# Where attention batches and statistics are placed in an eight-core attention and feed-forward kernel

## The edit

- Statistics: four 128-token tiles in each of the blocks 1 to 13, and a `stats_rows` after every second block (seven calls of it here for three before). The first loads of attention's K and V rings come after block 14 for block 12.
- Weights for `merge`: a w1/w2 item counts 6 for 10; the h2 items from 100 on and the first 24 w3 items of a tile, beside which the next tile's chain is laid, count 3 for 8. The total of 256 batches for a tile is the same, so h1 and the first 92 items of h2 get more of them.
- The copies of y for the second layer norm come two items later and not one.
- The last tile (`end`): its eight pieces of x are loaded together at its first Wo item into buffers that lie where attention's K and V rings were; y stays on chip, is neither stored nor loaded again, and the result is formed in its place.

```diff
@@ -189,6 +189,7 @@
         self.lnm = [P(f"lnm{i}", QT, F32, b + 152 + 2 * i) for i in range(2)]
         self.lnr = [P(f"lnr{i}", QT, F32, b + 156 + 2 * i) for i in range(2)]
         self.rsx = P("rsx", QT, F32, b + 154)
+        self.xs = [P(f"xs{i}", QT, F32, b + (64 if i < 4 else 136) + 2 * i) for i in range(NCD)]
         self.qst8 = [P(f"qst8_{i}", QT, BF16, 12 + i) for i in range(8)]
 
         ps = lambda n, c: self.ctx.enter_context(nc.psum_tensor(n, [128, c], F32))
@@ -759,6 +760,21 @@
         A = lambda c: self.asq[:, c * 1024: c * 1024 + 512]
         SQ = lambda c: self.asq[:, c * 1024 + 512: c * 1024 + 1024]
 
+        xt_of = {}
+        end = q == NQT - 1
+        xs = (lambda c: self.xs[c]) if end else (lambda c: self.io[c % 4])
+
+        def load_all():
+            for c in range(NCD):
+                xt_of[c] = self.dma("sy", self.xs[c][:], self.xT[q, :, c * QT:(c + 1) * QT],
+                                    f"ld_{'kv'[c // 4]}{c % 4}", self.kr_free[c % 4] + self.vr_free[c % 4])
+
+        def load(c):
+            if c < NCD and not end:
+                i = c % 4
+                xt_of[c] = self.dma("sy", self.io[i][:], self.xT[q, :, c * QT:(c + 1) * QT], f"ld_i{i}",
+                                    self.io_free[i])
+
         def wo_item(oc):
             assert self.n_norm == NCD * (q + 1), (q, self.n_norm)
             blk = (q, WO0 + oc // 4)
@@ -771,6 +787,8 @@
                                  self.obuf[:, ic * QT:(ic + 1) * QT], start=(ic == 0), stop=(ic == NCD - 1))
                 return i
             t = E("pe", mm, ww + self.ob_ok + fw)
+            if oc == 0 and end:
+                load_all()
             if oc % 4 == 3:
                 self.w_done(blk)
             def out():
@@ -783,14 +801,6 @@
                 self.ob_free = [t]
         for oc in range(NCD):
             items.append(Item(8, lambda oc=oc: wo_item(oc), (q, WO0 + oc // 4), oc % 4 == 3))
-        xt_of = {}
-
-        def load(c):
-            if c < NCD:
-                i = c % 4
-                xt_of[c] = self.dma("sy", self.io[i][:], self.xT[q, :, c * QT:(c + 1) * QT], f"ld_i{i}",
-                                    self.io_free[i])
-
         items += self.ln_items(A, SQ, lambda: self.a_ok, 0, 1, lambda: [load(c) for c in range(4)])
 
         def y_item(c):
@@ -803,12 +813,12 @@
             y = self.y1[:, c * QT:(c + 1) * QT]
             d = E("dve", lambda e: e.tensor_sub(tt[:], A(c), self.lnm[0][:]), self.ln_ok[0] + tw)
             d = E("dve", lambda e: e.tensor_mul(tt[:], tt[:], self.lnr[0][:]), [d])
-            d = E("dve", lambda e: e.tensor_add(y, tt[:], self.io[i][:]), [d, xt] + self.ln_pe)
+            d = E("dve", lambda e: e.tensor_add(y, tt[:], xs(c)[:]), [d, xt] + self.ln_pe)
             self.t_free[ts] = [d]
             self.io_free[i] = [d]
             self.mr_free[0] = [d]
             load(c + 4)
-            self.y_st = self.dma("sy", self.y1_sc[q, c], y, "st_y", [d])
+            self.y_st = d if end else self.dma("sy", self.y1_sc[q, c], y, "st_y", [d])
 
             def copies():
                 a = self.act(self.y1b[:, c * QT:(c + 1) * QT], y, AF.Copy, [d] + self.w12_pe)
@@ -816,7 +826,7 @@
                 self.y_ok[c] = [a]
             if c == 0:
                 self.y_ok = {}
-            self.put_off(1, copies)
+            self.put_off(2, copies)
         for c in range(NCD):
             items.append(Item(3, lambda c=c: y_item(c)))
 
@@ -880,7 +890,7 @@
             self.give(bb, [d])
             self.fb1_tok[oc] = [d]
             self.w12_pe = [toks[1]]
-        return [Item(10, lambda oc=oc: item(oc), (q, W12_0 + oc // 2), oc % 2 == 1) for oc in range(NCH)]
+        return [Item(6, lambda oc=oc: item(oc), (q, W12_0 + oc // 2), oc % 2 == 1) for oc in range(NCH)]
 
     def h_items(self, q, which):
         E = self.emit
@@ -995,10 +1006,11 @@
             tt = self.tmp[ts]
             d = E("dve", lambda e: e.tensor_sub(tt[:], F(c), self.lnm[1][:]), self.ln_ok[1] + tw)
             d = E("dve", lambda e: e.tensor_mul(tt[:], tt[:], self.lnr[1][:]), [d])
-            d = E("dve", lambda e: e.tensor_add(self.io[i][:], tt[:], self.io[i][:]), [d, yt_of[c]])
+            y = self.y1[:, c * QT:(c + 1) * QT] if end else self.io[i][:]
+            d = E("dve", lambda e: e.tensor_add(y, tt[:], y), [d] + ([] if end else [yt_of[c]]))
             self.t_free[ts] = [d]
             self.mr_free[1] = [d]
-            self.io_free[i] = [self.dma("sy", self.out[q, c], self.io[i][:], f"st_o{i}", [d])]
+            self.io_free[i] = [self.dma("sy", self.out[q, c], y, f"st_o{i}", [d])]
             self.fin_w = [d] + self.ln_pe
         for c in range(NCD):
             items.append(Item(3, lambda c=c: item(c)))
@@ -1036,7 +1048,8 @@
         self.w_ok = {}
         self.start()
         self.acc_w = self.w_ok["wv"] + self.w_ok["wq"]
-        spans = {1: (2, 12, 28), 3: (4, 28, 44), 7: (4, 44, 64)}
+        spans = {b: (2, 4 + 4 * (b + 1), 4 + 4 * (b + 3)) for b in range(1, 13, 2)}
+        spans[13] = (1, 60, 64)
         todo = []
         for b in range(1, NBLK):
             items = self.proj_items(b)
@@ -1057,7 +1070,7 @@
                     out += st[lo:hi]
                 items = out
             self.merge(items, self.att0_block(b - 1), 16)
-            if b == 12:
+            if b == 14:
                 self.chunks = list(self.chunk_order())
                 self.kvn, self.kv_tok, self.q_tok = {"k": 0, "v": 0}, {}, {}
                 self.kr_free = [self.rfree[0] + self.rfree[1] for _ in range(4)]
@@ -1085,6 +1098,8 @@
             wo, ln_a, ys, ln_b, ls = self.parts(chain[q + 1])
             cur += h2[:92]
             spans.append(cur)
+            for it in h2[100:] + w3[:24]:
+                it.w = 3
             cur = h2[92:100] + wo[:4] + h2[100:104] + wo[4:] + h2[104:112] + ln_a
             cur += self.mix(h2[112:], ys, 2) + w3[:3] + ln_b + self.mix(w3[3:22], ls, 2) + w3[22:]
         spans.append(cur)
```

## What the kernel has to compute

```python
def attention(x):                      # x: [2, 8192, 1024], 16 heads of 64
    q, k, v = proj(Wq), proj(Wk), proj(Wv)
    w = sigmoid(einsum('bhqd,bhkd->bhqk', q, k) * 64 ** -0.5)
    w = w / (w.sum(-1, keepdims=True) + 1e-6)
    return einsum('bhqk,bhkd->bhqd', w, v) @ Wo.T      # heads put together again

def ffn(x):                            # 1024 -> 4096 -> 4096 -> 4096 -> 1024
    h = silu(tlin(x, w1, s1)) * tlin(x, w2, s2)
    h = gelu(tlin(h, h1, hs1), approximate=False)
    h = gelu(tlin(h, h2, hs2), approximate=False)
    return tlin(h, w3, s3)                             # tlin(x, w, s) = (x @ w.T) * s

x = x + layernorm(attention(layernorm(x)))
x = x + layernorm(ffn(layernorm(x)))
```

## Where the time went without the edit

| what | value |
|---|---|
| median of 3 runs | 4653.88 us (4653.61 to 4921.45) |
| the profiled execution, its own time | 4651.71 us |
| span of its slowest core (core 5) | 4650.1 us |
| spans of all cores | 4638.5 to 4650.1 us |
| mean granted TensorE clock | 0.984 to 0.986 of full speed |
| TensorE busy (matmuls) | 4417.4 us, 95% |
| VectorE busy | 3158.0 us, 68% |
| ScalarE busy | 2875.2 us, 62% |
| the chain that ended last | TensorE 84%, VectorE 7%, ScalarE 4% |

### Its profile

One profiled execution on the slowest core, in us unless ns is written; L12 is line 12 of the kernel. 1 busy time (PEld: TensorE's weight loads), 2 busy tenths in 40 slices (PEclk: granted clock), 3 DMA queues, 4 the chain that ended last, 5 costly groups with the idle time before them and its releaser, 6 DMA issues.

```text
span 4650.1 us, 66489 instructions; the slowest of 8 cores (4638.5 to 4650.1 us)
## 1 busy us (share of the span) xinstructions
PE 4417.4 (95%) x23032; PEld 1622.8 (35%) x23032; DVE 3158.0 (68%) x3209; ACT 2875.2 (62%) x3154; POOL 200.2 (4%) x385
## 2 busy tenths in 40 slices
PE   6999999978999999989999999898999998999997
PEld 2333333323333333323333333233333333444443
DVE  4767776656888888788877777888877773330111
ACT  2667777766677777765677777675677774212221
POOL 0000000000000000000000000000000000000000
PEclk8999999989999999999999999999999999999999
DMA  7433333345666666757766666577666667798885
GB/s 205 134 95 104 107 93 76 74 109 102 132 139 135 136 136 138 143 123 145 148 140 140 138 138 138 133 146 145 139 140 138 138 136 151 146 182 154 152 152 124
DMA packets 180483, 621.00 MB, mean 134 GB/s; under 512 B 17472, under 2 KB 56512, under 8 KB 130240
## 3 DMA queue, kind: packets, MB, share of 16 engines
q0 software_dynamic: 54432, 396.39, 47.4%
q1 hardware_dynamic: 125728, 220.38, 16.5%
HBM read 959.58 MB, written 53.48 MB: 218 GB/s over the span
## 4 chain that ended last, share of the span: by engine, by line
PE 84%; DVE 7%; ACT 4%; issue 3%; DMA 2%; DVEq 0%; ACTq 0%; SPq 0%; POOLq 0%
PE psF L902 36%; PE psS L444 11%; PE psO L462 10%; PE psF L861 8%; PE psF L338 5%; PE psF L357 5%; PE psF L953 5%; ACT wtil L77 2%; DVE acc L500 1%; PE psF L468 1%; DVE acc L501 1%; PE psF L395 1%; PE psF L770 1%; PE psF L719 1%; DMA wring<-wb 1%
## 5 line engine op out<-in xcount | busy, mean ns | idle before, releaser
L77 ACT ACTIVATE wtil<-psS,rk 128x1024 bf16<-128x1024 f32 x2048 | 2163.7, 1112 | 806.0 <-PE psS L444 738.7
L902 PE MATMUL psF<-fb,wring 128*128 128x512 bf16 x8192 | 1877.1, 380 | 2.0 <-ACT fb L77 1.3
L902 PEld LDWEIGHTS psF<-fb,wring 128*128 128x128 bf16 x8192 | 753.3, 98 | 1078.3 <-issue 254.4
L500 DVE TENSOR_TENSOR acc<-acc,wtil 128x1024 f32<-128x1024 f32 x722 | 884.7, 1225 | 249.0 <-ACT wtil L77 191.1
L501 DVE TENSOR_TENSOR acc<-acc,wtil 128x1024 f32<-128x1024 f32 x722 | 884.6, 1225 | 77.0 <-DVE acc L500 1.4
L444 PE MATMUL psS<-qring,kring 64*128 64x512 bf16 x3072 | 480.8, 384 | 83.0 <-ACT wtil L77 82.6
L918 DVE SCALAR_TENSOR_TENSOR tmp<-tmp,psF 128x512 f32<-128x512 f32 x256 | 174.8, 683 | 491.3 <-ACT tmp L77 491.3
L462 PE MATMUL psO<-wtil,vring 128*64 128x512 bf16 x3072 | 485.8, 394 | 0.3 <-DVE oacc L564 0.3
L861 PE MATMUL psF<-ln,wring 128*128 128x512 bf16 x2048 | 461.3, 381 | 9.7 <-DVE tmp L872 9.2
L77 ACT ACTIVATE tmp<-psF,he 128x512 f32<-128x512 f32 x256 | 176.4, 689 | 333.9 <-PE psF L902 333.9
L74 POOL DMA_DIRECT2D wring<-wb x360 | 189.9, 528 | 3495.1 <-PE psS L444 2276.7
(11 more groups left out here) (108 smaller groups left out, 2352.0 us busy)
## 6 DMA issues: line engine op xcount, KB each, us to landing
wring<-wb POOLq DMA_DIRECT2D x360, 1024.0 KB, 9.3
kring<-K_sc SPq DMA_DIRECT2D x192, 256.0 KB, 5.1
vring<-V_sc SPq DMA_DIRECT2D x192, 256.0 KB, 6.7
xrb<-xr SPq DMA_DIRECT2D x64, 512.0 KB, 3.9
xTb<-xT POOLq DMA_DIRECT2D x18, 1024.0 KB, 11.1
K_sc<-kblk SPq DMA_DIRECT2D x16, 1024.0 KB, 5.1
V_sc<-vblk SPq DMA_DIRECT2D x16, 1024.0 KB, 13.1
io<-xT SPq DMA_DIRECT2D x32, 256.0 KB, 9.0
```

The source lines that it names most:

```text
L77: return self.emit("act", lambda e: e.activation(out, in_, func, **more), waits)
L500: d = E("dve", lambda e: e.tensor_tensor(dst, dst, wt[:, 0:1024], ALU.add), [sig[0]] + self.now("dve"))
L902: i = e.matmul(self.psF[bk][:], wt[:, ic * 128:(ic + 1) * 128], src[:, ic * QT:(ic + 1) * QT], start=(ic == 0), stop=(ic == NCH - 1))
```

## On the chip

The edit saved 1.2% of the run time.

| | before | after |
|---|---|---|
| median of 7 runs each | 4921.45 us (4653.61 to 5351.97) | 4996.94 us (4595.01 to 5339.51) |
| executions with no die disturbed | 4653.61 to 4654.07 us | 4595.01 and 4596.24 us |
| ratio after / before of those | | 0.9875, 95% interval 0.9846 to 0.9904 |
| the profiled execution, its own time | 4651.71 us | 4595.01 us |
| span of its slowest core | 4650.1 us (core 5) | 4593.5 us (core 1) |

In 5 of the 7 executions of the changed kernel the cores of one die ran at a mean granted clock of 0.82 to 0.95 while those of the other took 4585 to 4597 us at 0.99, and 4 of the 7 of the kernel before were longer too, for which the forecast had no term and which puts both medians outside its range whatever the kernel, so all that follows is of the other executions or of a core of the other die. The change makes the kernel about 58 us, 1.25%, faster.

What follows compares the result with a forecast made beforehand. The prediction took TensorE to bound the kernel and summed 45 us idle, 10 us clock and 3 us last tile, less 5 us new waits, to 53 us less: 4600 us, 8 times in 10 between 4555 and 4648.

Steps and rivals of the forecast that it cites:

- the moved batches: Chains and w1/w2: fewer attention batches there give back 45 us idle and 10 us clock, less 5 us new waits.
- 45 of idle time: Chain and w1/w2 stretches where batches are taken out: 45 of some 70 us of TensorE's idle time come back.
- 10 of clock: Same chain and w1/w2 stretches: 10 of 20 us lost to TensorE's low granted clock come back.
- 5 of new waits: h1 and h2, which receive the batches: VectorE goes from 88 to about 93 of 100 us, charged 5 us.
- Main cause: Chain and w1/w2: their own work holds up ScalarE and VectorE, so TensorE's score matmuls wait for sigmoids; fewer batches loosen that.
- The 110.3 us of waits for sigmoids: Total of score matmuls' waits for the sigmoid before them, nearly all such waits, laid to the chains and w1/w2.
- 20 us for the clock of two tiles: Chain and w1/w2 stretches: about 13 us lost to low clock in one, some 20 us with the next tile's.
- 13% more batches: h1 and h2 of the two tiles after the first: their share of batches rises by about 13%, from the weights.
- the last tile's residual is nil to 5 us: Last tile: closing chain has no transfer, only TensorE and then VectorE's operations, so gain is nil to 5 us; 3 us counted.
- the even statistics ... nil: K and V blocks: blocks 1 and 2 relieved, but four more groups add logarithm and exponential on ScalarE; net nil.
- The rival: h1 and h2: VectorE falls behind in bursts, idle time only moves, statistics groups stall blocks; about 4670 us, no separate chance given.
- Its second part: Statistics blocks: the new groups stall block after block; part of the about 4670 us case, no separate size or chance.

## Looking back

### Why the prediction was right in the sum and wrong in two terms

- **Time, direction, range.** It forecast 4600 us within 4555 to 4648, 53 us less than before; the changed kernel took 4595.01 and 4596.24 us, 58 us less, 0.9875 of before (0.9846 to 0.9904). That the two are so near is partly luck. For the moved batches it had 50 us (45 of idle time, 10 of clock, 5 of new waits off) and they brought 45 on the median core; for the last tile it had 3 and it brought 15; the later copies of y, some 8 us, it did not price; and the statistics, put at nothing, cost 13.
- **Main cause, as forecast.** TensorE bounds the kernel, and attention batches beside the chains (Wo, two layer norms and y) and beside w1/w2 made it wait for sigmoids. With both kinds of weights put back the changed kernel took 4635.41 us for 4595: the moved batches are 40 us of the 58. In tile 1 TensorE's idle time fell from 17.5 to 11.0 us in the chain and from 13.2 to 6.6 us beside w1/w2, and rose only from 2.9 to 4.2 us in h1 and h2. The split was off: the prediction had 45 us of idle time and 10 us of clock coming back, and between the kernels with and without the weights it is 30.5 and 17 us over the three tiles. The 5 us for new waits in h1 and h2 were not there: TensorE idles 10.2 us in the three of them with the moved batches and 10.8 without. The larger part belongs to w1/w2: with its weight alone back the time was 4622 to 4626 us, with the chain's alone back 4605 us.
- **Three readings that were off and did no harm.** The 110.3 us of waits for sigmoids that it laid to the chains and w1/w2 hold 28.8 us of K and V. It took 20 us for the clock of two tiles after reading 13 us in one; the stretches of the trace have 20.4. It had h1 and h2 of the later tiles take 13% more batches; by the score matmuls, four a batch, tile 1 took 193 for 167, 15% more.
- **Later copies of y: not priced.** Over the three tiles the changed kernel with both kinds of weights put back is 8 us shorter than the kernel before. That is left for the copies by difference; it was not tried by itself.
- **The step that failed first: "the last tile's residual is nil to 5 us".** It is some 15 us: the stretch from Wo to w1/w2 of that tile fell from 139.1 to 124.3 us, and with the last tile treated as the others the changed kernel took 4612.89 and 4613.41 us, 17.5 us more. The prediction read the chain of waits at the kernel's end, after 4380 us, where there is no transfer, and took it for the whole last tile. The loads mattered 450 us earlier, between Wo and w1/w2, where the window of 3900 to 4000 us showed TensorE busy 87 us at a clock of 0.95. There TensorE stood 10.8 us for the last square of y, VectorE having waited for x, whose loads landed a median of 16.0 us after their issue, next to the stores of y. With the last tile as the others in the changed kernel they landed after 20.7 us; with the same ring of buffers but y not stored, after 11.2 us, and that kernel took 4598.53 and 4599.67 us. So the stores of y next to the loads were the cost, and keeping y on chip is worth some 14 us. Loading all of x ahead adds the 3 to 4 us that remain, which is as much as executions of one kernel differ; whether it would have been enough by itself was not tried.
- **The step that failed second: "the even statistics ... nil".** They cost 12.6 us. The prediction counted the engines' work, which is the same. What counts is that a statistics item has the weight 1: four of them in a block make the division in `merge` place two batches side by side four times, and TensorE waits some 1.4 us each time for sigmoids. Such a block takes 56.4 us, one with five items or nine 51.8 us, one with none mostly 50.2 us. Spreading them evenly made five blocks of four items out of three. With the weight 0 and all else as in the changed kernel, the time was 4559.43 and 4560.39 us, 35 us less. Blocks 1 and 2, which were to be relieved, took 64.6 and 51.8 us before and 64.9 and 51.8 after. The logarithms and exponentials were rightly put at nothing: TensorE waits behind them once in either kernel, 1.8 and 1.7 us.
- **The rival, that the waits only move into h1 and h2, fell.** TensorE idles 4.2 and 3.9 us there in tiles 1 and 2, for 3.3 before, with VectorE busy 538.6 of 635.0 us in tile 1. Its second part, new groups of statistics that stall block after block, has the place right, but it is the weight of the items that stalls the blocks and not the groups.

The account by stretches, on the median core: moved batches 45.4 us, later copies 8.4, last tile's chain 14.8, statistics -12.6, the first tile's chain 1.3; together 57.3 us, for 58 measured. The 45.4 are 40 in the time, because the slowest core of the changed kernel lost some 6 us more than the median core to a low clock (last section).

### What to carry to other kernels

When work of two engines is interleaved by weights, look at the order that comes out and not at the mean rate: a small item of weight 1 can push two dependent batches next to each other, and here a gap of the same length that came back in block after block was the sign. In this kernel the auxiliary items did best when they counted nothing (35 us less). The last tile, which runs without the batches that fill its neighbours' gaps, had waits that a view of the kernel's end did not show, so the chain of such a tile should be read by itself, with its transfers, and not only the end of the kernel.

### What the hardware showed that was not expected

The same idle time may or may not cost clock. In the changed kernel TensorE idles 3.2 us before the second layer norm's sums of tile 1 on all eight cores. On cores 1 and 5 the granted clock then is the half one (1.2 GHz) for 6.8 us, and for 3.4 us at two other places of the same chain, at gaps of 1.4 and 2.6 us; that stretch takes 188.3 us. On the other six cores it stays at the full one (2.4 GHz) through the same gap, and the stretch takes 182.5 us on the median core. The program is the same, so some 6 us of a core's time hang on something other than its order of instructions; what that is, no run here shows. The slowest core sets the metric, so such luck on one core counts.
